# One Softplus function in place of a four-pass softplus in a selective scan kernel

**Profiler page.** One profiled execution on the slowest core, in us unless ns is written; L12 is line 12 of the kernel. 1 busy time (PEld: TensorE's weight loads), 2 busy tenths in 40 slices (PEclk: granted clock), 3 DMA queues, 4 the chain that ended last, 5 costly groups with the idle time before them and its releaser, 6 DMA issues.

```text
span 791.4 us, 19538 instructions
## 1 busy us (share of the span) xinstructions
PE 689.2 (87%) x7206; PEld 605.9 (77%) x7206; DVE 742.9 (94%) x801; ACT 592.8 (75%) x1179; POOL 680.3 (86%) x573
## 2 busy tenths in 40 slices
PE   4487889798998979899897989989798998979896
PEld 3276778787887878888787878878787887878784
DVE  5559999999999999999999999999999999999996
ACT  4768687778878777887877788787778778777623
POOL 3249999899989989999998999999898999989992
PEclk8669999999999999999999999999999999999999
DMA  4867577584867758586685858676494966748301
GB/s 110 192 188 211 155 162 228 136 228 135 208 196 160 220 133 219 153 215 190 153 235 125 217 155 208 194 161 212 119 251 138 213 192 157 221 129 223 100 14 40
DMA packets 190034, 136.46 MB, mean 172 GB/s; under 512 B 84914, under 2 KB 169716, under 8 KB 189940
## 3 DMA queue, kind: packets, MB, share of 16 engines
q1 hardware_dynamic: 188978, 134.42, 63.9%
q10 hardware_dynamic: 962, 0.80, 0.4%
HBM read 111.59 MB, written 23.59 MB: 171 GB/s over the span
## 4 chain that ended last, share of the span: by engine, by line
POOL 73%; issue 23%; PE 1%; DVE 1%; DMA 1%; POOLq 1%; ACT 0%; SPq 0%; DVEq 0%; ACTq 0%
POOL states L456 63%; POOL past L424 6%; POOL a_first L439 3%; POOL carry L429 1%; DMA xt<-in_x_t 1%; PE misc L1254 0%; POOLq L423 0%; PE y L1058 0%; DMA out_y<-xs 0%; PE misc L1212 0%; DVE xs L981 0%; POOLq L455 0%; DVE end_stats L971 0%; ACT xs L611 0%; SPq L350 0%
## 5 line engine op out<-in xcount | busy, mean ns | idle before, releaser
L456 POOL TENSOR_TENSOR states<-states,c_all 128x1024 f32<-128x1024 f32 x255 | 603.1, 2367 | 20.6 <-DVE states L796 1.8
L796 DVE TENSOR_TENSOR_SCAN states<-decay,dbx 128x1024 f32<-128x1024 f32 x256 | 582.7, 2278 | 13.7 <-PE dbx L1026 6.3
L489 ACT ACTIVATE decay<-dtt,a_neg 128x508 f32<-128x508 f32 x504 | 327.2, 711 | 1.8 <-DVE states L796 1.8
L1026 PE MATMUL dbx<-b_diag,u_stack 128*128 128x64 bf16 x4096 | 274.1, 247 | 22.9 <-DVE states L796 15.2
L1026 PEld LDWEIGHTS dbx<-b_diag,u_stack 128*128 128x128 bf16 x4096 | 248.5, 122 | 41.0 <-DVE states L796 22.0
L1058 PE MATMUL y<-ident,states 128*128 128x128 f32 x2048 | 269.9, 275 | 7.9 <-ACT xs L611 4.2
L1058 PEld LDWEIGHTS y<-ident,states 128*128 128x128 f32 x2048 | 234.8, 142 | 35.3 <-issue 18.4
L424 POOL TENSOR_TENSOR past<-a_first,states 128x8 f32<-128x8 f32 x192 | 47.6, 248 | 54.1 <-DVE states L796 52.0
L1170 PE MATMUL misc<-w_ffn,e_t 128*128 128x256 f32 x240 | 67.8, 405 | 0.0
L619 ACT ACTIVATE rstd<-stats,eps_col 128x2 f32<-128x2 f32 x60 | 17.5, 292 | 47.1 <-DVE stats L863 47.1
L530 ACT ACTIVATE u_parts<-misc 128x512 bf16<-128x512 f32 x32 | 19.1, 597 | 44.1 <-PE misc L1105 44.1
(11 more groups left out here) (107 smaller groups left out, 579.1 us busy)
## 6 DMA issues: line engine op xcount, KB each, us to landing
c_all<-c_scr SPq DMA_DIRECT2D x128, 512.0 KB, 4.8
u_stack<-u_scr SPq DMA_DIRECT2D x256, 128.0 KB, 3.9
u_scr<-u_parts SPq DMA_DIRECT2D x30, 384.0 KB, 4.0
out_y<-xs SPq DMA_DIRECT2D x31, 256.0 KB, 3.6
xt<-in_x_t SPq DMA_DIRECT2D x14, 512.0 KB, 5.7
b_diag<-b_scr SPq DMA_DIRECT2D x240, 8.0 KB
b_scr<-b_parts SPq DMA_DIRECT2D x16, 128.0 KB, 2.0
u_scr<-u_parts SPq DMA_DIRECT2D x6, 128.0 KB, 2.6
```

The lines of the kernel that those rows point to most:

```text
L456: nc.gpsimd.tensor_tensor(h[:], h[:], c_all[:, g // H, ls], ALU.mult).then_inc(S["prod_ok"], 1)
L489: nc.scalar.activation(decay[g][:, :, j, 1:LS], dtt[c.par][:, h, :].rearrange("p (s l) -> p s l", l=LS)[:, :, 1:LS], ACT.Exp, scale=a_neg[ ...
L796: nc.vector.tensor_tensor_scan(out=states[r][:].rearrange("p g l -> p (g l)"), data0=decay[g][:, ls].rearrange("p g l -> p (g l)"), data1= ...
L1026: last = nc.tensor.matmul(dbx[r][:, b, :, k * BL:(k + 1) * BL].rearrange("p g l -> p l g"), u_stack[c.par][:, blk, h * P:(h + 1) * P], b_d ...
```

**Timings so far.**

- time, median of 3 runs: 793.28 us (791.82 to 795.34)
- time of the profiled execution: 793.49 us
- its span: 791.4 us
- VectorE busy: 742.9 us, 94%
- TensorE busy: 689.2 us, 87%
- GpSimd busy: 680.3 us, 86%
- ScalarE busy: 592.8 us, 75%
- granted TensorE clock, mean: 0.976 of 2.4 GHz
- one scan (L796), VectorE: 2278 ns, 256 of them
- one product with C (L456), GpSimd: 2367 ns, 255 of them
- one pass of softplus on VectorE (L808, L814, L827), 300 to 500 us: 685, 686, 692 ns, 8 of each
- one pass of softplus on ScalarE (L506, L508, L514, L519), 300 to 500 us: 600, 631, 627, 616 ns, 8 of each
- chain that ended last: GpSimd 73%, issue 23%

**Task.**

```python
proj = x @ x_proj_w.T + x_proj_b
dt_r, Bm, C = jnp.split(proj, [64, 80], axis=-1)
dt = jax.nn.softplus(dt_r @ dt_proj_w.T + dt_proj_b)      # the time step
A = -jnp.exp(A_log)
dA = jnp.exp(jnp.einsum('bld,dn->bldn', dt, A))           # the decays
dBX = (dt * x)[..., None] * Bm[:, :, None, :]             # u = dt * x, times B
h[l] = dA[l] * h[l - 1] + dBX[l]                          # done as a log-step scan
x = layernorm(x + jnp.einsum('bldn,bln->bld', h, C))
w = ternary(weight) * alpha                               # 1, 0 or -1 by 0.7 * mean(|weight|)
x = layernorm(x + x @ w.T + bias)
```

**Modification.** ScalarE's Softplus function reads z from its bank and writes the time step itself, once for each half. The four ScalarE passes, the three VectorE passes and their buffers' roles go. Softplus lies in another table set than Exp and Ln, so in each chunk ScalarE loads that set in slot 2, and loads the old one again after the second half in slot 4. Between the two loads no Exp or Ln may run, so the decays of slots 3 and 4 move to later slots. The transposes and splits of B and u move by half a slot to a slot, and VectorE's second u from slot 8 to slot 7. At the start, the first u comes ahead of the making of the ternary weights on VectorE, the first chunk's steps stand as a list of their own on ScalarE and TensorE, and the load of the first segment of C is issued after the first two loads of u. The diff, cut:

```diff
+SOFTPLUS_SET = 24
+DECAYS = {0: (0,), 1: (1,), 2: (2,), 5: (3,), 6: (4,), 7: (5,), 8: (6, 7), 9: (8,), 10: (9,), 11: (10,), 12: (11,),
+          13: (12,), 14: (13, 14), 15: (15,)}
...
@@ sync, start
-            c_load(first, 0, 0, None)
+            first_u_save(0, 0)
             first_b()
-            for part in range(PARTS):
-                first_u_save(0, part)
+            first_u_save(0, 1)
+            first_u_save(0, 2)
             first_u_load(0, 0)
             first_u_load(0, 1)
+            c_load(first, 0, 0, None)
...
@@ scalar
-            def exp_of(c, q):
...
-            def one_more(c, q):
...
-            def log_of(c, q):
...
+            def load_set(number):
+                nc.scalar.add_instruction(mybir.InstLoadActFuncSet(
+                    name=nc.get_next_instruction_name(), engine=mybir.EngineType.Activation, act_func_set_id=number,
+                    ins=[], outs=[]))
+
+            def soft_plus(c, q):
+                act.wait_ge(S["z_ps"], c.times(2, q + 1))
+                if c.off >= 2:
+                    act.wait_ge(S["aarg_ok"], c.times(2, -4 + q + 1))
+                    act.wait_ge(S["ut_ok"], c.times(2, -4 + q + 1))
+                nc.scalar.activation(dtt[c.par][:, :, q * QL:(q + 1) * QL], half(q), ACT.Softplus).then_inc(S["dtt_ok"], 1)
...
                 if (s, place) == (1, 1):
-                    exp_of(c, 0)
-                if (s, place) == (2, 0):
-                    one_more(c, 0)
                     b_part1(c)
                 if (s, place) == (2, 1):
-                    log_of(c, 0)
+                    b_part2(c)
+                    load_set(SOFTPLUS_SET)
                 if (s, place) == (3, 0):
-                    b_part2(c)
+                    soft_plus(c, 0)
                 if (s, place) == (3, 1):
                     b_part3(c)
                 if (s, place) == (4, 1):
-                    exp_of(c, 1)
-                if (s, place) == (5, 0):
+                    soft_plus(c, 1)
+                    load_set(EXP_LN_SET)
+                if (s, place) == (5, 1):
                     u_part1(c, 0)
-                    one_more(c, 1)
                     first_exps(c, 0)
-                if (s, place) == (5, 1):
-                    log_of(c, 1)
-                if (s, place) == (6, 0):
+                if (s, place) == (6, 1):
                     u_part2(c, 0)
-                if (s, place) == (7, 0):
+                if (s, place) == (7, 1):
                     u_part3(c, 0)
...
-                    if place == 0 and i.off and s < 8 and i.exists():
-                        decays(i, 2 + s // 4, k)
-                    if place == 0 and s >= 8 and (i + 1).exists():
-                        decays(i + 1, s // 4 - 2, k)
+                    for p in DECAYS.get(s, ()):
+                        if place == 0 and p < 8 and i.off and i.exists():
+                            decays(i, 2 + p // 4, p % 4)
+                        if place == 0 and p >= 8 and (i + 1).exists():
+                            decays(i + 1, p // 4 - 2, p % 4)
...
@@ vector
-            def relu_plus(c, q):
...
-            def less_rounded(c, q):
...
-            def plus_log(c, q):
...
             def prep(c, s, place):
-                step = (s, place)
-                for q in range(2):
-                    if step == ((2, 0), (5, 0))[q]:
-                        relu_plus(c, q)
-                    if step == ((3, 0), (6, 0))[q]:
-                        less_rounded(c, q)
-                    if step == ((3, 1), (6, 1))[q]:
-                        plus_log(c, q)
-                    if step == ((4, 0), (8, 0))[q]:
-                        u_of(c, q)
+                if (s, place) == (4, 0):
+                    u_of(c, 0)
+                if (s, place) == (7, 0):
+                    u_of(c, 1)
...
+            u_of(first, 0)
+            ternary()
+            u_of(first, 1)
...
@@ tensor
                 if step == (1, 0):
                     z_of(c, 0)
+                if step == (1, 1):
+                    b_transposed(c)
                 if step == (2, 0):
-                    b_transposed(c)
-                if step == (2, 1):
                     take_b(c, 0)
-                if step == (3, 1):
+                if step == (3, 0):
                     take_b(c, 1)
                 if step == (4, 0):
                     z_of(c, 1)
-                if step == (4, 1):
+                if step == (5, 0):
                     u_transposed(c, 0)
-                if step == (5, 1):
+                if step == (6, 0):
                     take_part(c, 0, 0)
-                if step == (6, 1):
+                if step == (7, 0):
                     take_part(c, 0, 1)
```

More of the change, by code:

```diff
@@ L65 @@
 LATE = (1, 3)
+DECAYS = {0: (0,), 1: (1,), 2: (2,), 5: (3,), 6: (4,), 7: (5,), 8: (6, 7), 9: (8,), 10: (9,), 11: (10,), 12: (11,),
+          13: (12,), 14: (13, 14), 15: (15,)}
+FIRST_DECAYS = {0: (0, 1), 1: (2,), 2: (3,), 5: (4, 5), 6: (6, 7), 7: (8,), 8: (9,), 9: (10,), 10: (11,)}
 STATS = {5: (0, 0), 9: (0, 1), 12: (1, 0), 15: (1, 1)}
@@ L160, in selective_scan_ternary_kernel @@
         proj = sb("proj", [PROJ, LC])
-        e_t = sb("e_t", [P, QT, D])
-        w_t = sb("w_t", [P, QT, D])
+        turned = sb("turned", [P, QT, D])
+        end_turned = sb("end_turned", [P, QT, D])
         ut = sb("ut", [P, H, QL])
@@ L179, in selective_scan_ternary_kernel @@
         xs = [sb(f"xs{k}", [P, LT, D]) for k in range(2)]
-        xnt = e_t[:, :, :].rearrange("p t d -> p (t d)").rearrange("p (h l) -> p h l", h=H)
+        xnt = turned[:, :, :].rearrange("p t d -> p (t d)").rearrange("p (h l) -> p h l", h=H)
         stats = sb("stats", [P, LT // QT, QT * 3])
@@ L195, in selective_scan_ternary_kernel @@
             proj_ok b1_ok b2_ok b3_ok
-            abs_z exp_z w_z ln_z rp_ok v_ok dtt_ok ut_ok u1_ok u2_ok u3_ok aarg_ok afirst_ok
+            dtt_ok ut_ok u1_ok u2_ok u3_ok aarg_ok afirst_ok
             decay0_ok scan_ok past_ok first_ok carry_ok dbx_ok prod_ok y_ok y_sum0 y_sum1
@@ L215, in selective_scan_ternary_kernel @@
         end_bank = [misc[0], misc[1], spare]
-        end_xnt_buf = [e_t[:, :, :].rearrange("p t d -> p (t d)").rearrange("p (h l) -> p h l", h=H),
-                       w_t[:, 0, :].rearrange("p (h l) -> p h l", h=H), w_t[:, 1, :].rearrange("p (h l) -> p h l", h=H)]
+        end_xnt_buf = [turned[:, :, :].rearrange("p t d -> p (t d)").rearrange("p (h l) -> p h l", h=H),
+                       end_turned[:, 0, :].rearrange("p (h l) -> p h l", h=H), end_turned[:, 1, :].rearrange("p (h l) -> p h l", h=H)]
         def end_tiles(g):
@@ L497, in half @@
                 return misc[q][:, :].rearrange("p (h l) -> p h l", h=H)
-            def exp_of(c, q):
[L500 to L508, removed]
-            def one_more(c, q):
[L511 to L514, removed]
-            def log_of(c, q):
-                act.wait_ge(S["w_z"], c.times(2, q + 1))
-                act.wait_ge(S["rp_ok"], c.times(2, q + 1))
-                nc.scalar.activation(e_t[:], w_t[:], ACT.Ln).then_inc(S["ln_z"], 1)
+            def load_set(number):
[8 more added lines that the diff above has]
+                nc.scalar.activation(dtt[c.par][:, :, q * QL:(q + 1) * QL], half(q), ACT.Softplus).then_inc(S["dtt_ok"], 1)
             def u_part1(c, q):
@@ L639, in xn_transposed @@
                     act.wait_ge(S["ffn_ps"], c.times(LT, q * QT))
-                act.wait_ge(S["dtt_ok"], preps(c) * 2)
                 nc.scalar.activation(xnt[:], misc[q][:, :].rearrange("p (h l) -> p h l", h=H),
                                      ACT.Copy).then_inc(S["xnt_ok"], 1)
-            def preps(c):
-                return min(c.off + 3, NCH)
             def post(c, s, place):
@@ L675, in slot @@
             def slot(i, s):
-                k = s % 4
                 for place in range(2):
@@ L683, in slot @@
                             prep(i + (1 + early), s - early * UPC, place)
-                    if place == 0 and i.off == 0 and s < 12:
-                        decays(i, 1 + s // 4, k)
-                    if place == 0 and i.off and s < 8 and i.exists():
-                        decays(i, 2 + s // 4, k)
-                    if place == 0 and s >= 8 and (i + 1).exists():
-                        decays(i + 1, s // 4 - 2, k)
-            nc.scalar.add_instruction(mybir.InstLoadActFuncSet(
-                name=nc.get_next_instruction_name(), engine=mybir.EngineType.Activation, act_func_set_id=EXP_LN_SET,
-                ins=[], outs=[]))
+                    if place == 0 and i.off == 0:
+                        for p in FIRST_DECAYS.get(s, ()):
+                            decays(i, 1 + p // 4, p % 4)
+                    for p in DECAYS.get(s, ()):
[3 more added lines that the diff above has]
+                            decays(i + 1, p // 4 - 2, p % 4)
+            load_set(EXP_LN_SET)
             for dst, src, arrived in ((a_neg[:], a_log.rearrange("(h p) n -> p h n", p=P), S["a_in"]),
```

(75 more changed lines are left out.)

**Forecast.** The prediction took VectorE to set the pace, with GpSimd's 30.6 us of waits for scans as the steady part's ceiling. From 793.3 us it took off 26 there and 4 at the start: 763 us, range 753 to 776.

**Effect.** Run time went down by 5.4%.

| | before | after |
|---|---|---|
| time, median | 793.49 us | 750.73 us (748.31 to 751.68) |
| ratio | | 0.9456, interval 0.9424 to 0.9488 |
| span of the profiled execution | 791.4 us | 746.6 us |

The account below looks back on a forecast made before the run.

Parts of the forecast that it names:

- What bounds the kernel: Steady part: VectorE sets the pace, busy 196.04 of 200 us, GpSimd (184.18) and TensorE (182.92) close behind.
- Not all 66 us of VectorE's passes can come back: Steady part: six VectorE passes removed per chunk, about 66 us over 16 chunks; GpSimd, losing no work, limits the gain.
- The ceiling of 30.6 us: GpSimd's waits for scans ahead of its carry product, 60 to 770 us: 30.6 us, the most the steady part can gain.
- A few of GpSimd's waits will stay, gain 26 us: Steady part: TensorE waits 24.2 us for ScalarE's splits of u, so some GpSimd waits stay; gain 26 us.
- ScalarE "has slack, so this pays nothing itself": ScalarE loses 5.0 us of passes, gains 1.2 plus 2.6 with table loads; having slack, this itself gains nothing.
- The start, 4 us: Start: ternary weights no longer precede the first time step, splits of u come about 5 us earlier; gain 4 us.
- The way to the slower side, 805 us: Table switches and bunched decays delay ScalarE's queue, some 3 us a chunk lost against 2 gained: 805 us; chance of slower 0.06.

**Why the prediction was right in its direction and too small in its size.**

**What bounds the kernel: right.** The prediction said that VectorE sets the pace, and that removing its six softplus passes a chunk, 0.69 us each, lets GpSimd run without waiting for scans. This is the main cause of the measured 42.8 us. GpSimd's listed waits between its seventh and last product fell from 34.1 to 1.2 us, and with six idle VectorE passes of the same size put in their slots, all else as changed, the kernel took 782.8 us instead of 750.7: 32 us back, and 34.9 us of waits with them (one execution).

**Not all 66 us of VectorE's passes can come back: right.** The forecast was that GpSimd, which lost no work, becomes the limit. In the changed kernel it is busy 194.22 of 200 us in the middle, and its waits for scans there are 0.2 us. A chunk takes 43.4 us (608.2 us for 14), and before 46.1. VectorE did not become idle by it: it is busy 195.25 of the same 200 us. Its busy time as a whole fell by 46.2 us, not 66, as other operations of it got longer, the small `shift` ones of the layer norms by 12.5 us.

**The ceiling of 30.6 us: mis-sized.** It was read from one row of waits, those ahead of the carry within a chunk. Two other rows of the same engine held 3.8 us more (2.0 and 1.8), and 4.9 us more came from its own spans and from gaps too short to be listed. In the kernel before, a carry product starts 2.32 us after the start of the product ahead of it where nothing is in its way, and 2.49 us after it elsewhere, with no wait in the row:

```profile
357.17 2.36 POOL L456 TENSOR_TENSOR states<-states,c_all 128x1024 f32<-128x1024 f32 x1
359.49 0.21 POOL L424 TENSOR_TENSOR past<-a_first,states 128x8 f32<-128x8 f32 x1
359.78 2.36 POOL L456 TENSOR_TENSOR states<-states,c_all 128x1024 f32<-128x1024 f32 x1
362.27 0.22 POOL L424 TENSOR_TENSOR past<-a_first,states 128x8 f32<-128x8 f32 x1
```

**"A few of GpSimd's waits will stay, gain 26 us": the step that failed.** The forecast held back 4.6 of the 30.6 us, on the ground that TensorE waited 24.2 us for ScalarE's splits of u. But of GpSimd's 34.1 us of waits 32.9 came back, and with the 4.9 us of spans and short gaps the gain from the seventh product to the last was 37.9 us instead of 26. TensorE's waits had gone as well: those for the splits fell from 24.2 to 5.3 us, and those for u, 25.3 us before and not in the forecast, to none that is listed. The runs point to two reasons. With six passes a chunk put back on ScalarE, TensorE waited 17.7 us for the splits; with the B and u steps back at their places of before it waited 1.2 us for them. So the wait on which the step rested went with ScalarE's relief, which the forecast priced at nothing. The wait for u hangs on the places, which had no term at all: with them put back and Softplus kept, TensorE waited 30.3 us for u, GpSimd 25.4 us for scans, and the kernel took 782.4 us.

So the relief of VectorE alone is worth little without the moves, and the moves little without the relief: with either taken away alone, the kernel loses 32 of the 43 us. They are not two terms of a sum, and neither are the two halves of the move: the B chain alone at its old places cost 5.5 us, the u chain alone 2.3 us. Part of the 32 us that the old places cost is a stall that the kernel before did not have: u itself took 2.7 to 2.8 us in 11 of 14 chunks, against 1.63 us once and at most 1.15 us otherwise before the change.

**ScalarE "has slack, so this pays nothing itself": half right.** The table loads, 1283 ns each, cost nothing that shows: ScalarE then still waits 33.6 us in all for z, and from 60 to 770 us no wait of VectorE for the time step is listed. But its slack is not the 22% that the page shows. With six passes a chunk put back on it (busy 175 of 200 us) the kernel took 765.8 us, 15 more, as TensorE stood behind its splits and copies. What the net relief of ScalarE in the change gave by itself was not measured.

**The start, 4 us: mis-sized and with the wrong cause.** It gave 6.3 us by the seventh product. The prediction named the ternary weights, which no longer stand ahead of the first time step. With them put back ahead of the first u, and the load of C too, the kernel took 748.3 us, no more than the changed one. The splits do come as early as forecast: the last one of the first half of u starts at 16.55 us, before at 22.09. But the first fill gains only 2.1 us, 29.17 against 31.28, as its data, which has to go through DRAM, now takes 12.0 us from the end of that split instead of 8.6. Even these 2.1 us are within the scatter, as kernels with the same start have it from 28.2 to 31.3 us:

```profile
16.55 0.60 ACT L535 ACTIVATE u_parts<-misc 128x512 bf16<-128x512 f32 x1 [0.48 <-PE misc L1080]
```
```profile
29.17 1.89 PE L993 MATMUL dbx<-b_diag,u_stack 128*128 128x64 bf16 x16 [8.15 <-DMA u_stack<-u_scr]
```

What decides over the seventh product are the places of the steps that prepare the next chunk meanwhile: with both chains at their old places and this start kept it starts at 66.97 us, later than the 65.40 before, and with the B chain alone back at 63.31, against 59.10. Counted from the first fill that is 35.7 us with both back, 32.8 with the B chain, 29.9 in the changed kernel and 34.1 before. So the gain of the start came with the moves, of the B chain above all. These are single profiled executions.

**The way to the slower side, 805 us: not what happened.** ScalarE's decays held nothing up: between 60 and 770 us no wait of a scan for a decay is listed.

**What stays open.** Of the 31.6 us that the old places cost, 8.4 go with the lock-out of u by GpSimd: with one operand of u taken from PSUM, which keeps its size and place but computes other values, the old places cost only the other 23.2. About 8 of these lie ahead of the seventh product. Those behind it are put down to TensorE's stalls by its waits in the trace; no run took those stalls away alone. Why the two halves of the move, 5.5 and 2.3 us alone, make 31.6 together is seen in part: u takes 2.7 us or more in 11 of 14 chunks with both back, in one with the B chain alone, and in none with the u chain alone. What the decays' new slots and the first chunk's own list of steps are worth was not tried.

**What to carry to other kernels.**

Where three engines are each busy over 90%, take all rows of the waits of the engine that follows the bottleneck, and the short gaps in its timeline, as the ceiling of a gain, not one row. Don't count a wait of another engine as lasting when the same change moves the steps on both its sides. And time the relief and the new places apart and together: here each looked worth 32 of 43 us when taken back alone. A step put at another place can also meet a new stall, as u did, so look whether the kernel before had it.

**What the runs showed of the hardware.**

In these traces a VectorE multiplication with both operands in SBUF and a GpSimd operation don't run at the same time: whichever starts second stands still. In the changed kernel u starts at 350.65 us, under a product that ends at 351.01, takes 0.91 us instead of 0.68, and GpSimd's carry product then takes 0.66 us instead of 0.22:

```profile
350.65 0.91 DVE L806 TENSOR_TENSOR ut<-dtt,xt 128x512 f32<-128x512 f32 x1
```
```profile
348.66 2.35 POOL L461 TENSOR_TENSOR states<-states,c_all 128x1024 f32<-128x1024 f32 x1
350.97 0.66 POOL L429 TENSOR_TENSOR past<-a_first,states 128x8 f32<-128x8 f32 x1
351.71 2.38 POOL L461 TENSOR_TENSOR states<-states,c_all 128x1024 f32<-128x1024 f32 x1
```

With one operand taken from PSUM instead, u takes 0.68 us, the carry products a mean of 216 ns instead of 280, and the kernel 737.3 us instead of 750.7. The longest u of the loop begins just behind a product: 2.81 us with the old places. The Trainium skill, page "SBUF — State Buffer", section "SBUF: two separate sides", says that such an operation and a GpSimd one that reads SBUF share a pair of ports, and that whichever starts first holds it for its whole length. The trace agrees in both directions (2.81 us, 0.66 us).

Switching ScalarE's table set and back took 1283 ns each and no more. The load begins where the pass before it ends, and the next pass begins where it ends:

```profile
351.23 0.60 ACT L516 ACTIVATE dtt<-misc 128x512 f32<-128x512 f32 x1 [2.40 <-PE misc L1063]
351.84 1.28 ACT L506 ACT_TABLE_LOAD   x1
353.14 1.33 ACT L494 ACTIVATE decay<-dtt,a_neg 128x508 f32<-128x508 f32 x2
```

The Trainium skill, page "ScalarE: Activation LUTs", section "What ACT_TABLE_LOAD costs", adds about 1380 ns of drain to each switch of the set. These rows leave 0.03 us around the load, and of the 32 loads after the first none has more than 0.02 us ahead of it, so the measurement decides here: 1.3 us a switch. By the 2.66 us that this page of the Trainium skill gives for a switch, an estimate for the two would be 5.3 us a chunk; they took 2.6.

Softplus, as one function, took 597 ns for 128x512 from PSUM, as Abs did (600 ns).
